# Conv layers in one unrolled stage: channels-first input from the host, and scores only in 128-token diagonal blocks

### Which function is being tuned?

```python
th = jnp.einsum('btnc,lc->btnl', x, Wt)
ph = jnp.einsum('btnc,lc->btnl', x, Wp)
g = jnp.einsum('btnc,lc->btnl', x, Wg)
sw = jnp.einsum('bikl,bijl->bijk', ph, th)
spatio = jnp.einsum('bijk,bikl->bijl', sw, g) / Nv
tw = jnp.einsum('btjl,bijl->bijt', ph, th)
temporal = jnp.einsum('bijt,btjl->bijl', tw, g) / Tv
st = (spatio + temporal) / (Tv + Nv)
out = jnp.einsum('bijl,cl->bijc', st, Ww) + x
mean = out.mean(axis=(0, 1, 2))
var = out.var(axis=(0, 1, 2))
return (out - mean) * jax.lax.rsqrt(var + BN_EPS) * gamma + beta
```

### What does the change do?

Load stage and both conv stages become one stage with all 16 element steps written out. The host gives x, the weights and the affine parameters transposed, so nothing is turned before the first projection; the weights are loaded for both layers at the start. g is projected with channels on partitions, as theta and phi are, and turned by eight transposes. Scores are taken in eight blocks of 128 x 128 per element: four of consecutive tokens (four times each), and four of the tokens with the same remainder modulo 4 (eight joints each). Scores and their application are plain fp32 products, without parts. Normalising goes element by element, just ahead of its use. `inverse_root` gets a parameter for its second call. The removed functions are those in the listing above; new code with its unchanged lines:

```diff
-    tok = np.arange(S)
-    same_time = tok[:, None] // N == tok[None, :] // N
-    same_joint = tok[:, None] % N == tok[None, :] % N
-    mix = (same_time / np.float32(N) + same_joint / np.float32(T)) / np.float32(T + N)
-    mix = mix.astype(np.float32).reshape(TB, P, S).transpose(1, 0, 2)
-        "c_mix": np.ascontiguousarray(mix),
+        "c_mix": np.stack([(q // N == k // N) / np.float32(N), (q % JB == k % JB) / np.float32(T)], 1).astype(
+            np.float32) / np.float32(T + N),
...
-def load_tokens(net, ahead):
...
-def conv_weights(net, layer, ctx):
...
-def conv_block(net, layer, to_tokens, weights, ahead=None):
...
+def product(pe, out, left, right, first=True, last=True):
+    (left_high, left_low), (right_high, right_low) = left, right
+    pe.matmul(out, left_low, right_high, start=first, stop=False)
+    pe.matmul(out, left_high, right_high, start=False, stop=False)
+    return pe.matmul(out, left_high, right_low, start=False, stop=last)
+def cut(parts, *at):
+    return tuple(part[at] for part in parts)
+def block_of(tokens, which, i):
+    if which == 0:
+        return tokens[:, i * P:(i + 1) * P]
+    return tokens[:, :].rearrange("p (m r) -> p m r", r=TB)[:, :, i]
+def conv_layers(net):
     nc = net.nc
+    LAYERS = 2
+    STEPS = LAYERS * B
...
+    THETA, PHI, G, W = range(4)
+    W1_AT = 2
+    every = slice(None)
     with ExitStack() as ctx:
+        sb = lambda name, shape, dt=F32: net.sb(f"conv_{name}", shape, dt, ctx)
+        ps = lambda name, shape: net.ps(f"conv_ps_{name}", shape, F32, ctx)
...
+        xT = sb("x_channels", [P, B, KC, S])
+        w_in = [sb(f"w_in{l}", [P, 4, C]) for l in range(LAYERS)]
+        w_parts = [tuple(sb(f"w_{part}{l}", [P, 4, C], F32R) for part in ("high", "low")) for l in range(LAYERS)]
+        mix = sb("mix", [P, 2, P])
+        affine = [sb(f"affine{l}", [P, 2, KC]) for l in range(LAYERS)]
+        x_parts = [tuple(sb(f"x_{part}{p}", [P, KC, S], F32R) for part in ("high", "low")) for p in range(2)]
+        theta, phi, gT = (sb(name, [P, S]) for name in ("theta", "phi", "gT"))
+        g = sb("g", [P, 2, TB, LAT])
+        mixed = sb("mixed", [P, 2, TB, P])
+        st = tuple(sb(f"st_{part}", [P, S], F32R) for part in ("high", "low"))
         stats = sb("stats", [P, KC, B, 6])
+        norm = sb("norm", [P, 7, KC])
         mv = sb("mv", [P, KC, 2])
+        ps_theta = ps("theta", [P, S])
+        ps_phi = ps("phi", [P, S])
+        ps_gT = ps("gT", [P, S])
+        ps_g = ps("g", [P, 2, TB, LAT])
+        ps_s = ps("s", [P, 2, TB, P])
+        ps_st = ps("st", [P, S])
+        ps_out = (ps_phi, ps_gT)
...
         with nc.Block() as block:
             @block.sync
             def _(sp):
+                def load_x(b):
+                    sp.dma_start(xT[:, b, :, :], net.dram["x"][:, b, :, :]).then_inc(x_in[b], 16)
+                w0 = net.dram["L0_conv_w"]
+                sp.dma_start(w_in[0][:, 0:2, :], w0[:, 0:2, :]).then_inc(w0_in[0], 16)
+                load_x(0)
+                sp.dma_start(w_in[0][:, 2:4, :], w0[:, 2:4, :]).then_inc(w0_in[1], 16)
+                sp.dma_start(net.ident[:, :], net.dram["c_ident"]).then_inc(ident_in, 16)
+                sp.dma_start(mix[:, :, :], net.dram["c_mix"]).then_inc(mix_in, 16)
+                load_x(1)
+                load_x(2)
+                sp.dma_start(w_in[1][:, :, :], net.dram["L1_conv_w"]).then_inc(w1_in, 16)
+                for b in range(3, B):
+                    load_x(b)
+                for l in range(LAYERS):
+                    sp.dma_start(affine[l][:, :, :], net.dram[f"L{l}_conv_affine"]).then_inc(affine_in[l], 16)
             @block.tensor
             def _(pe):
+                def project(n):
+                    l, xs = n // B, x_parts[n % 2]
+                    pe.wait_ge(x_high, n + 1)
+                    if n % B == 0:
+                        pe.wait_ge(x_low_v, low_v_count(n))
+                    else:
+                        pe.wait_ge(x_low_p, low_p_count(n))
+                    for j, out, ready in ((THETA, ps_theta, theta_ready), (PHI, ps_phi, phi_ready),
+                                          (G, ps_gT, gT_ready)):
+                        if j == THETA:
+                            pe.wait_ge(w_low[l], 1)
+                            if n:
+                                pe.wait_ge(theta_taken, n)
+                        elif n >= 2:
+                            pe.wait_ge(out_added, (n - 2) * KC + j)
+                        if j == G and n == 0:
+                            pe.wait_ge(w_low[l], 2)
                         for k in range(KC):
+                            last = product(pe, out[:, :], cut(w_parts[l], every, j, slice(k * P, (k + 1) * P)),
+                                           cut(xs, every, k, every), k == 0, k == KC - 1)
+                        last.then_inc(ready, 1)
+                def weigh(n):
+                    pe.wait_ge(masked, (n + 1) * 2)
+                    pe.wait_ge(g_taken, n + 1)
+                    if n:
+                        pe.wait_ge(st_low, n)
+                    for h in range(2):
+                        for i in range(TB):
+                            last = pe.matmul(block_of(ps_st, h, i), g[:, h, i, :], mixed[:, h, i, :],
+                                             start=h + i == 0, stop=h == 1 and i == TB - 1, skip_group_check=True)
+                    last.then_inc(st_ready, 1)
+                def score(n):
+                    pe.wait_ge(theta_taken, n + 1)
+                    pe.wait_ge(phi_taken, n + 1)
+                    for h in range(2):
+                        if n:
+                            pe.wait_ge(masked, (n - 1) * 2 + h + 1)
+                        for i in range(TB):
+                            last = pe.matmul(ps_s[:, h, i, :], block_of(phi, h, i), block_of(theta, h, i),
+                                             start=True, stop=True)
+                        last.then_inc(scored, 1)
+                def turn(n):
+                    pe.wait_ge(gT_taken, n + 1)
+                    if n:
+                        pe.wait_ge(g_taken, n)
+                    else:
+                        pe.wait_ge(ident_in, 16)
+                    for h in range(2):
+                        for i in range(TB):
+                            last = pe.transpose(ps_g[:, h, i, :], block_of(gT, h, i), net.ident[:, :])
+                    last.then_inc(g_turned, 1)
+                def output(n):
+                    l = n // B
+                    pe.wait_ge(st_low, n + 1)
+                    for c in range(KC):
+                        product(pe, ps_out[c][:, :], cut(w_parts[l], every, W, slice(c * P, (c + 1) * P)),
+                                cut(st, every, every)).then_inc(out_ready, 1)
+                def element(n, first, last):
+                    if not last:
+                        project(n)
                     if not first:
+                        weigh(n - 1)
+                    if not last:
+                        score(n)
+                        turn(n)
+                    if not first:
+                        output(n - 1)
+                for l in range(LAYERS):
+                    for b in range(B + 1):
+                        element(l * B + b, b == 0, b == B)
+                for b in range(B):
+                    pe.wait_ge(normed_a, B + b + 1)
+                    pe.wait_ge(normed_v, B + b + 1)
+                    if b >= 2:
+                        pe.wait_ge(copied, b - 1)
+                    dst = (ps_g, ps_s)[b % 2]
                     for t in range(TB):
...
+                        for c in range(KC):
+                            last = pe.transpose(dst[:, t // 2, t % 2 * KC + c, :], xT[:, b, c, t * P:(t + 1) * P],
+                                                net.ident[:, :])
+                    last.then_inc(turned, 1)
             @block.scalar
             def _(act):
+                def split_w(l, at, loaded):
+                    act.wait_ge(loaded, 16)
+                    act.activation(w_parts[l][0][:, at, :], w_in[l][:, at, :], ACT.Copy).then_inc(w_high[l], 1)
+                def normalise(n):
+                    act.activation(xT[:, n % B, 0, :], xT[:, n % B, 0, :], ACT.Identity, bias=shift[:, 0:1],
+                                   scale=scale[:, 0:1]).then_inc(normed_a, 1)
+                def split_x(n):
+                    b = n % B
+                    if n >= B:
+                        act.wait_ge(normed_a, b + 1)
+                        act.wait_ge(normed_v, b + 1)
+                    else:
+                        act.wait_ge(x_in[b], 16)
+                    if n >= 2:
+                        act.wait_ge(gT_ready, n - 1)
+                    act.activation(x_parts[n % 2][0][:, :, :], xT[:, b, :, :], ACT.Copy).then_inc(x_high, 1)
+                def take(ready, n, out, source, taken):
+                    act.wait_ge(ready, n + 1)
```

(231 more changed lines are left out.)

249 lines of the change are left out of this document (13 added, 236 removed).

### What does the profiler show before the change?

One profiled execution on the slowest core, in us unless ns is written; L12 is line 12 of the kernel. 1 busy time (PEld: TensorE's weight loads), 2 busy tenths in 40 slices (PEclk: granted clock), 3 DMA queues, 4 the chain that ended last, 5 costly groups with the idle time before them and its releaser, 6 DMA issues. The chain is left out here.

```text
span 2271.4 us, 43839 instructions
## 1 busy us (share of the span) xinstructions
PE 2016.1 (89%) x15328; PEld 1624.8 (72%) x15328; DVE 1617.3 (71%) x3064; ACT 1286.5 (57%) x2255; POOL 712.3 (31%) x689
## 2 busy tenths in 40 slices
PE   6969776999987999999997658999984799999997
PEld 5858633566656788899997325666572699999997
DVE  3867766888837776756664778888757777777775
ACT  3434443777753443355654545777731488888885
POOL 2323200323310000068876001332300255555553
PEclk8989997999998999999999778999996899999999
DMA  4000034222204100066564442222115377777773
GB/s 131 1 0 0 0 82 114 59 57 62 61 8 149 51 29 19 11 115 119 114 86 64 133 117 64 62 60 55 36 51 162 125 229 226 227 217 212 227 227 84
DMA packets 176887, 218.59 MB, mean 96 GB/s; under 512 B 34169, under 2 KB 152610, under 8 KB 176354
## 3 DMA queue, kind: packets, MB, share of 16 engines
q1 hardware_dynamic: 146402, 175.19, 25.1%
q0 software_dynamic: 30336, 41.44, 11.1%
HBM read 161.25 MB, written 54.79 MB: 95 GB/s over the span
## 5 line engine op out<-in xcount | busy, mean ns | idle before, releaser
L1502 ACT ACTIVATE L_attn_probs<-L_attn_ps_t 128x512 f32<-128x512 f32 x640 | 359.7, 597 | 76.3 <-PE L_attn_ps_t L1419 67.8
L1401 PE MATMUL L_attn_ps_m<-L_attn_k,L_attn_q 96*128 96x512 bf16 (+3 forms) x1024 | 275.2, 310 | 29.5 <-DMA L_attn_k<-L_k_parts 27.4
L1366 POOL TENSOR_SCALAR_AFFINE_SELECT L_attn_probs<-L_attn_probs 128x512 f32<-128x512 f32 x256 | 153.7, 637 | 410.3 <-ACT L_attn_probs L1502 410.3
L1419 PE MATMUL L_attn_ps_t<-L_attn_q,L_attn_k 98*128 98x512 bf16 (+3 forms) x1024 | 247.0, 303 | 5.6 <-ACT L_attn_probs L1502 4.3
L2685 POOL DMA_INDIRECT out<-L_experts_result,L_moe_give x78 | 161.4, 2069 | 208.3 <-DVE L_experts_result L2857 196.4
L1403 PE MATMUL L_attn_ps_m<-L_attn_causal,L_attn_ident 128*128 128x128 bf16 x1024 | 198.0, 225 | 0.0
L2703 PE MATMUL L_experts_ps_y<-L_experts_w_high,L_experts_hT_low 128*128 128x256 f32 x624 | 179.6, 288 | 0.0
L2703 PE MATMUL L_experts_ps_h<-L_experts_xT_high,L_experts_w_low 128*128 128x256 f32 x624 | 177.7, 285 | 0.0
L2704 PE MATMUL L_experts_ps_h<-L_experts_xT_high,L_experts_w_high 128*128 128x256 f32 x624 | 177.5, 284 | 0.0
L2705 PE MATMUL L_experts_ps_h<-L_experts_xT_low,L_experts_w_high 128*128 128x256 f32 x624 | 177.5, 284 | 0.0
L2705 PE MATMUL L_experts_ps_y<-L_experts_w_low,L_experts_hT_high 128*128 128x256 f32 x624 | 176.4, 283 | 0.0
(11 more groups left out here) (456 smaller groups left out, 6069.9 us busy)
## 6 DMA issues: line engine op xcount, KB each, us to landing
L_staged_w<-L_ffn_w SPq DMA_DIRECT2D x78, 1024.0 KB, 6.6
L_attn_q<-L_q_parts SPq DMA_DIRECT2D x64, 192.0 KB
L_attn_q<-L_q_parts SPq DMA_DIRECT2D x64, 128.0 KB
L_moe_rows<-L_wo_normed SPq DMA_DIRECT2D x16, 512.0 KB, 2.9
L_q_parts<-L_qkv_q_parts SPq DMA_DIRECT2D x32, 192.0 KB, 3.0
L_q_parts<-L_qkv_parts SPq DMA_DIRECT2D x32, 192.0 KB, 3.3
load_rows<-x SPq DMA_DIRECT2D x8, 512.0 KB, 7.1
L_attn_q<-L_q_parts SPq DMA_DIRECT2D x64, 64.0 KB
```

The source lines that it names most:

```text
L1366: return pool.affine_select(out=block, in_=block, compare_op=ALU.is_ge, fill=0.0, base=0, pattern=columns, channel_multiplier=-1)
L1401: pe.matmul(bank[:, at:at + width], q[j][0:96, head, qb * P:(qb + 1) * P], k[j][0:96, 0:width], start=True, stop=False)
L1419: last = pe.matmul(bank[:, at:at + width], k[j][0:98, kb * P:(kb + 1) * P], q[j][0:98, head, kb * P:S], start=True, stop=True)
L1502: act.activation(probs[j % 2][:, place[unit], :], ps_t[:, n % 2, :], ACT.Exp, scale=scale).then_inc(exped, 1)
```

### What were the times without the change?

| | us |
|---|---|
| median of 3 executions (2270.7 to 2276.84) | 2272.53 |
| span of the profiled execution | 2271.4 |
| TensorE busy, whole span (89%) | 2016.1 |
| VectorE busy (71%) | 1617.3 |
| ScalarE busy (57%) | 1286.5 |
| first token rows on chip, first transpose (L203) | 5.61 |
| first projection of layer 0 / of layer 1 | 32.27 / 158.31 |
| batch-norm parameters of layer 0 / of layer 1 ready | 145.87 / 272.08 |
| last copy of tokens to rows (L492) ends | 287.1 |

### What did the forecast say?

The prediction took TensorE to bound both conv loops. Savings of 45 us in the loops, 23 at the start and 9 between the layers sum to 77 us; it forecast 2197 us, 8 times in 10 between 2186 and 2212.

### Did it help?

Change in run time: -2.8%.

The changed kernel takes 2209.66 us, median of 4 executions (2206.85 to 2210.93), against 2271.89 us before (2270.7 to 2276.84): ratio 0.9719, interval 0.9705 to 0.9733. That is faster, by 62 us, and inside the predicted range of 2186 to 2212; the predicted value was 2197. The profiled execution of the changed kernel was the fastest of its four (2206.85 us), and the spans of the two profiles lie 66.3 us apart, 4 more than the medians.

The account below looks back on a forecast made before the run.

Parts of the forecast that it names:

- TensorE bounds the loops: Both conv layers' element loops: TensorE is busy for 104.6 of 108.57 and 108.59 us, so it sets their time.
- The price of the products: TensorE's products per element in both conv layers: 12.3 us before, 9.9 us after, 2.4 us less.
- side case: Conv layers' plain fp32 products at a stride of four elements cost double; the kernel then takes near 2230 us.
- filling, draining and the slow first products: Ends of each conv layer's loop: added to 10 us per element, they make a layer about 86 us.
- its own sum: Savings over the conv stages: 45 us in both layers, 23 at the start, 9 between layers, 77 us together.
- The waits: Each element of the old conv loops: waits fill 1.3 us of a 13.6 us period and mostly go.
- Start and layer change: Before the first projection, 32.27 us falls to about 9, 23 saved; between the layers, 17.5 us falls by 9.
- The tail: After the last conv layer, with the transposes to tokens: stays as it is, nothing saved.
- The way to a slower kernel: Both conv layers: TensorE granted half its clock, about 100 us come back, 2300 us; chance of slower 0.03.

### Why was the prediction right, and the term that missed?

**The main cause.** The kernel became 62 us faster (2271.89 to 2209.66). The two traces, whose spans lie 66.3 us apart, put this down to three things: 24.0 us at the start, where the first projection moved from 32.27 to 8.30 us; 9.3 us between the layers (17.5 to 8.2 us); and 32.2 us in TensorE's two loops of products (108.6 and 108.7 to 93.0 and 92.0 us). In the loops TensorE has less to do: from start to start an element's products take 11.1 us in place of about 12.3. By the same paces its scores and their application fell from 5.5 to 4.6 us, and g with its transposes from 2.6 to 2.2. The stages after the conv layers kept their time to within 0.7 us.

**TensorE bounds the loops: right.** The prediction read it from TensorE's busy share. In the old kernel four subtractions per element were left out, those that make the low part of the masked scores. VectorE's busy time in a loop fell from 81 to 61 us, GpSimd's from 39 to 16 or less; an element still took 13.0 us, and the kernel 2273.7 us against 2274.4, no change; only the ends of the loops gave 1.1 and 0.7 us in the trace. In the changed kernel cheaper products alone (consecutive tokens on both sides of all scores) took the period from 11.08 to 9.98 us and the kernel to 2193.1. So the largest piece of the removed splitting bought nothing in the steady element; that fewer and shorter products did is read from the paces, as no run had the new score blocks in the old loop. The other removed subtractions (theta, phi and g) were not tested alone.

**The price of the products: the step that missed.** The prediction put an element of the changed kernel at 9.9 us of products and 10 us of period, and a layer at 86 us. The period is 11.08 us and the layers take 93.0 and 92.0, 13.0 us more in both. It priced all plain fp32 products at 0.22 us and held a price for reading every fourth token only as a side case. That price is real: four of the eight score products read phi and theta at a stride of four fp32 elements and take 416 ns a record with loads of 332 ns, where the consecutive ones take 275 and 192. With consecutive tokens on both sides the period fell to 9.98 us, as forecast, the layers to 84.1 and 84.0, and the kernel to 2193.1 us. So the stride costs 16.9 us in the two loops, and 16.5 in the medians. The other 3.9 us lie the other way: filling, draining and the slow first products take about 4 us per layer, where 6 were allowed.

The Trainium skill, page SBUF — State Buffer, section Door 1: The DMA port swizzle, says that SBUF has cachelines of 16 bytes and that an access which crosses to a new one pays. A stride of four fp32 elements is 16 bytes, so each element lies on a line of its own, and the slower reads here agree. The section also gives four fp32 as how far one can stride for free; a step of four was not free here, and shorter steps were not run. The same section says that any access to PSUM which is not contiguous slows matmuls much. Here the measurement differs and decides: the application writes half of its blocks to PSUM at the same stride, and all its records take 270 to 275 ns.

**How much of the number is luck.** The two errors (the stride, 16.9 us too little; filling and draining, 3.9 too much) partly cancel. The stated value is also 1.5 us off its own sum, as 77 us below 2272.53 is 2195.5 and not 2197. The side case was a double price on the products at a stride, "near 2230", which is outside the range. The price did double: a strided product takes about 0.49 us from start to start in place of 0.22. The kernel still came in at 2209.66, because only the four products that read at a stride pay, and the four that write their result at one do not. By the prediction's own 0.22 us four doubled products are 14 us in 16 elements and eight are 28; its 33 is neither. The measured time lies 2.3 us inside the upper end of the range, so the range held with little to spare.

**Not the sum of two prices.** With only the streamed side made consecutive the kernel took 2206.8 us, with only the loaded side 2206.4. One strided side costs almost what two do (0.97 us per element with the loaded side strided, 0.90 with the streamed side, 1.06 with both). This fits the load of one product running beside the stream of another.

**The waits: a smaller term than the prediction said.** It divided the loop by eight, got 13.6 us and counted 1.3 us of waits per element. The steady period before was 13.0 us (94.19 to 107.19 between openings); the rest was filling, draining and the slow clock of the first products (0.43 us from start to start in place of 0.23). So the steady element gave 1.9 us: about 1.2 from products (12.3 to 11.1 us) and 0.7 from short waits. Some of these waits, of TensorE's weight loads, were for VectorE: for the masked scores, up to 0.5 us each, and for the low part of g, up to 0.4.

**Start and layer change: right in size and place** (23 forecast, 24.0 measured; 9 forecast, 9.3 measured). The host layout alone took the old kernel from 2274.9 to 2256.0 us: 17.5 us earlier at the first projection, 1.9 at the layer change. The other 6.5 and 7.4 us belong to the rest of the change, which no run takes apart. The traces show what is gone: with the layout alone the engines waited to 9.7 us for the stage of transfers to end, GpSimd took 2.4 us over a low part that VectorE now makes in 1.2, the whole tensor was normalised before the second layer's first element, and that layer's weights were split between the layers.

**The tail: right.** From the last product to the next stage, 22.09 us before and 22.03 after. The way to a slower kernel (half the clock through both layers) did not occur: the granted clock in the loops is 0.98 to 1.00. The 100 us given for it are low by the prediction's own terms: 9.9 us at half the clock are 9.9 us more, 158 us in 16 elements.

### What carries over to other kernels?

Price a product by the address step of its operands as well as by its columns and type: fp32 reads 16 bytes apart cost this kernel 16 us, and mending one operand alone gives nearly nothing back. Before counting removed element-wise work as a gain, check that the bound engine waits for it; and take a loop's period from start to start in its steady part, not from its length over the number of turns. When a stage of transfers comes first, look at when the next stage may begin, as well as at when the data lands.

### What did the runs show of the hardware that I had not expected?

- Plain fp32 products of 128 columns whose operands step 16 bytes: 397 to 416 ns a record with either or both sides strided, 275 ns with none; from start to start about 0.24 us with both, 0.11 with none. The transposes of the same layout, which load gT at that stride in four of eight, keep their pace: eight in 0.85 us. Their loads are longer, a median of 190 ns against 142 for the consecutive transposes at the end of the conv stage.
- Writing products to PSUM at a stride of four fp32 elements cost nothing: 270 to 275 ns.
- Subtractions of 256 columns on VectorE with both inputs in SBUF took 2.57 and 2.56 us beside GpSimd subtractions of 1024 columns, 0.42 without them, and 0.41 with the first input in PSUM. The Trainium skill, page SBUF — State Buffer, section SBUF: two separate sides, says that VectorE and GpSimd share a port pair as an exclusive lock, and that a VectorE instruction with two SBUF inputs takes part in it against a GpSimd instruction that reads SBUF. This trace agrees: the second of VectorE's two ends at 139.00 us, 0.28 after GpSimd's second (138.72).
